# Expert FFN of an attention tile in two turns of the score ring, the first-stage chunks together and the output chunks together

## Chip, cores and metric

The kernel runs on one core of one Trainium2 chip. The metric is the device time of one execution in microseconds (us). Five engines work side by side and meet at semaphores: TensorE (PE, matrix products into the accumulator PSUM), VectorE (DVE), ScalarE (ACT), GpSimd (POOL) and SyncE (SP, which starts DMA transfers).

## What is computed

Two layers over x of 2048 tokens and 128 features. The first has a windowed attention and a ternary linear layer. The second, which the change concerns, adds to x a full attention with 16 heads of width 8 and a small expert FFN whose one expert is chosen for the whole input. Cut to that layer:

```
xn  = layernorm(x)                                  # (1, 2048, 128)
q, k, v = split(xn @ w_in.T + b_in)                 # 16 heads, width 8
att = softmax(einsum(q, k) * 8**-0.5, over keys)    # 2048 x 2048 per head
opt = (sum over keys of att) * v ...                # einsum 'blmh,blhd->blhd'
x1  = x + opt @ w_out.T + b_out
h   = relu(xn @ W1[e] + b1[e])                      # 128 -> 512
x   = x1 + h @ W2[e] + b2[e]                        # 512 -> 128
```

In that einsum v carries the query's index, so a row's weights only enter by their sum. The kernel still forms scores, row maxima, exponentials and sums, and no product of weights and values.

## The kernel before

The tokens are cut into 16 tiles of 128 queries (t = 0 to 15). Of a tile and a head the scores against all 2048 keys are formed in two halves of 1024 keys, so a tile has 32 halves (`HALVES`). A half fills two PSUM banks. PSUM has eight, so there are four pairs of banks, the ring (`BUFS` = 4): what stands at turn p of a tile uses pair p mod 4.

A half goes through three engines. TensorE writes it with two matmuls of 512 columns (`score_half`, L1205) once the pair is free (`wait_free`). VectorE takes the negated row maxima (`max_half`, L855). ScalarE takes the exponential with that bias and the row sums along with it (`exp_half`, L578), and its end counts `l_slots` up, which frees the pair for the half four turns later. Every engine works in the order of the turns.

A tile has 36 turns (`TURNS`): the 32 halves and, at the places that the table `OTHERS` gives, four turns of other work: A at 14, C at 20, B at 26, D at 32.
- A and B: two 128-wide chunks each of the FFN's first stage (`hidden`: TensorE L1296, then ScalarE's ReLU with the bias, L668, into `hT`).
- C and D: two chunks each of its second stage, as one accumulation of two matmuls (`expert_out`, L1305), then VectorE's addition to x1 (`add_ffn`, L997).
- The second bank of A's pair takes the replication of the previous tile's attention factor (`replicate`, L1284; VectorE multiplies it with v, `weigh`, L980). The second bank of B's pair takes its output projection (`attn_out`, L1289; VectorE adds it, `finish`, L988). After `finish` SyncE stores that tile.

VectorE also reduces the previous tile's 32 maxima behind turn 1 (`row_maxima`, L972), and ScalarE does a small exponential behind turn 3 (`combine_exp`, L658). Tile 0's first eight halves run in the first layer's last steps, turns 8 to 35 before the loop; its A waits for the expert's weights and its halves of the second 1024 keys wait for the last keys. Tiles 1 to 15 are a loop on each engine. All sizes and orders here are written by hand; no scheduler moves anything.

Of the kernel before, what the change touches and what calls it, by code (L numbers as in the profile page):

```python
# [8 lines left out]
ALU = mybir.AluOpType  # L9
ACT = mybir.ActivationFunctionType  # L10
# [3 lines left out]
P = 128  # L14
C = 128
# [9 lines left out]


NS, BUFS = 2, 4
OTHERS = {14: "A", 20: "C", 26: "B", 32: "D"}
HALVES = [(h, s) for s in range(NS) for h in range(H1)]
NC = len(HALVES)  # L30
TURNS = list(HALVES)
for _p in sorted(OTHERS):
    TURNS.insert(_p, OTHERS[_p])
AT = {v: k for k, v in OTHERS.items()}

EARLY = 8
EXPERTS, FF = 8, 512
FC = FF // P
# [10 lines left out]
def two_layers(nc, x, wq, wk, wv, wo, q_norm_w, k_norm_w, ffn_w, ln_gamma, ln_beta,  # L49
# [6 lines left out]
    with ExitStack() as ctx:  # L56
        def sb(name, shape, dt=F32):
            return ctx.enter_context(nc.sbuf_tensor(name, shape, dt))

        def sem(name):  # L60
            return ctx.enter_context(nc.semaphore(name))


        ps = ctx.enter_context(nc.psum_tensor("ps", [P, 8, 512], F32))
# [15 lines left out]
        w_outT = sb("w_outT", [P, C])  # L80
# [3 lines left out]
        c1T = sb("c1T", [P, FC])  # L84
# [47 lines left out]
        optT = sb("optT", [P, P])  # L132
# [74 lines left out]
        def later(t, n=0):  # L207

            return not isinstance(t, int) or t - n > 0

        def tok(t):
            return bass.ds(t * P, P)
# [260 lines left out]
        def _(act):  # L473
# [183 lines left out]
                act.wait_ge(comb, t * 5 + 1)  # L657
                act.activation(fT[:, 2, :], fT[:, 1, :], ACT.Exp).then_inc(comb_e, 1)  # L658

            def hidden(t, g):  # L660

                act.wait_ge(h_done, t * 2 + g + 1)
                if later(t):
                    act.wait_ge(ffn_done, t * 2)
                b = 2 * (AT["AB"[g]] % BUFS)
                for n in range(2):
                    f = 2 * g + n
                    last = act.activation(hT[:, f, :], ps[:, b, n * P:(n + 1) * P], ACT.Relu, bias=c1T[:, f:f + 1])  # L668
                last.then_inc(h_ready, 1)

            def attend(t, lagged, start=0):
                for p, turn in enumerate(TURNS):
                    if p < start:
                        continue
                    if isinstance(turn, tuple):
                        exp_half(t, turn, 2 * (p % BUFS))
                    if lagged and p == 3:
                        combine_exp(t - 1)
                    if turn in ("A", "B"):
                        hidden(t, "AB".index(turn))  # L680

            attend(0, False, EARLY)
            with act.Fori(1, T) as t:
# [5 lines left out]
        def _(dve):  # L689
# [293 lines left out]
            def finish(t):  # L983

                dve.wait_ge(o_done, t + 1)
                dve.wait_ge(ffn_added, (t + 1) * 2)
                xv = x1[:, bass.ds(t, 1), :].rearrange("p a c -> p (a c)")
                dve.tensor_tensor(xv, xv, ps[:, 2 * (AT["B"] % BUFS) + 1, 0:C], ALU.add).then_inc(o_ready, 1)  # L988

            def add_ffn(t, g):  # L990
                dve.wait_ge(ffn_done, t * 2 + g + 1)
                if g:
                    dve.wait_ge(ffn_added, t * 2 + 1)
                elif not later(t):
                    dve.wait_ge(biased, 2)
                xv = x1[:, bass.ds(t, 1), :].rearrange("p a c -> p (a c)")
                dve.tensor_tensor(xv, xv, ps[:, 2 * (AT["CD"[g]] % BUFS), 0:C], ALU.add).then_inc(ffn_added, 1)  # L997

            def maxima(t, lagged, start=0):
                for p, turn in enumerate(TURNS):  # L1000
                    if p < start:
                        continue
                    if isinstance(turn, tuple):
                        max_half(t, turn, 2 * (p % BUFS))
                    if lagged and p == 1:
                        row_maxima(t - 1)
                    if lagged and turn == "A":
                        weigh(t - 1)
                    if lagged and turn == "B":
                        finish(t - 1)  # L1010
                    if turn in ("C", "D"):
                        add_ffn(t, "CD".index(turn))

            maxima(0, False, EARLY)
            with dve.Fori(1, T) as t:
# [9 lines left out]
        def _(pe):  # L1025
# [49 lines left out]
            for j in range(2):  # L1075
                last = pe.matmul(ps[:, 6, C:2 * C], w_kv[:, j, :], w_kv[:, j, :], start=(j == 0), stop=(j == 1))
# [5 lines left out]
            for j in range(CH):  # L1082
                last = pe.transpose(ps[:, 4 + j // 4, (j % 4) * P:(j % 4 + 1) * P], wq_s[:, j, :], ident[:])
# [3 lines left out]
            for j in range(2, 4):  # L1087
                last = pe.transpose(ps[:, 6, j * P:(j + 1) * P], w_kv[:, j, :], ident[:])
# [197 lines left out]
            def attn_out(t):  # L1286

                pe.wait_ge(opt_ready, t + 1)
                pe.matmul(ps[:, 2 * (AT["B"] % BUFS) + 1, 0:C], optT[:], w_outT[:], start=True, stop=True  # L1289
                          ).then_inc(o_done, 1)  # L1290

            def hidden(t, g):

                for n in range(2):
                    f = 2 * g + n
                    last = pe.matmul(ps[:, 2 * (AT["AB"[g]] % BUFS), n * P:(n + 1) * P], w1e[:, f:FF:FC],  # L1296
                                     xn1T[:, tok(t)], start=True, stop=True)
                last.then_inc(h_done, 1)

            def expert_out(t, g):  # L1300

                pe.wait_ge(h_ready, t * 2 + g + 1)
                for n in range(2):
                    f = 2 * g + n
                    last = pe.matmul(ps[:, 2 * (AT["CD"[g]] % BUFS), 0:C], hT[:, f, :], w2e[:, f, :],  # L1305
                                     start=(n == 0), stop=(n == 1))
                last.then_inc(ffn_done, 1)

            def wait_free(p, t, first, lagged):

                q, s, lg = p - BUFS, t, lagged
                if first and q < EARLY:
                    if p % BUFS < 2:
                        pe.wait_ge(l_slots, EARLY - 1 + p % BUFS)
                    else:

                        pe.wait_ge(pTa_copied, 2 * T)
                        pe.wait_ge(pTd_copied, 2 * T)
                        pe.wait_ge(gate_step, 2)
                        pe.wait_ge(rem_ready, T)  # L1320
                    return
                if q < 0:
                    q, s, lg = q + len(TURNS), t - 1, True
                user = TURNS[q]
                if isinstance(user, tuple):
                    pe.wait_ge(l_slots, s * NC + (HALVES.index(user) + 1))
                elif user in "CD":
                    pe.wait_ge(ffn_added, s * 2 + (1 + "CD".index(user)))
                else:
                    pe.wait_ge(h_ready, s * 2 + (1 + "AB".index(user)))  # L1330
                    if lg:
                        pe.wait_ge(opt_ready if user == "A" else o_ready, s)

            def attend(t, first, lagged):
                for p, turn in enumerate(TURNS):
                    if first and p < EARLY:
                        continue
                    b = 2 * (p % BUFS)
                    wait_free(p, t, first, lagged)
                    if isinstance(turn, tuple):  # L1340
                        h, c = turn
                        if h % 8 == 0 and c == 0:
                            pe.wait_ge(q_in[h // 8], (t + 1) * 16)
                        if first and h == 0:
                            pe.wait_ge(kst_in[3], 48)
                        score_half(turn, b)

                    if turn == "A" and first:
                        pe.wait_ge(exp_in, 64)
                    if turn == "A" and lagged:  # L1350
                        replicate(t - 1)
                    if turn == "B" and lagged:
                        attn_out(t - 1)
                    if turn in ("A", "B"):
                        hidden(t, "AB".index(turn))
                    if turn in ("C", "D"):
                        expert_out(t, "CD".index(turn))

            attend(0, True, False)
            with pe.Fori(1, T) as t:  # L1360
# [47 lines left out]
```

## Time and profile before

| | us |
|---|---|
| median of 3 runs (906.97 to 907.85) | 907.21 |
| the profiled execution, its span | 907.1 |
| VectorE busy | 818.4 |
| TensorE busy | 813.0 |
| ScalarE busy | 795.6 |
| GpSimd busy | 185.9 |

The first layer fills the first 250 us or so, the second attention the rest. Busy times are of the whole span; a TensorE matmul's end is modelled, so the starts of its rows tell more than their ends. A wait shows as a gap on the engine that waits, and its releaser is inferred from semaphores.

### The profile page before, as it was taken

The page shows a single profiled execution, that of the slowest core. Times are in us where ns is not written, and L with a number is a line of the kernel's source. Part 1 is how long each engine was busy: PE and PEld are TensorE (multiplying, and loading weights), DVE is VectorE, ACT ScalarE, POOL GpSimd, SP SyncE. Part 2 cuts the span into 40 slices and gives each one's busy share as a digit, 9 for nine tenths or more (in the row PEclk, how much of TensorE's full clock was granted, in tenths as well). Part 3 has the DMA queues.
Part 4 walks back from the last instruction along what each step waited for, and adds up shares of the span by engine and source line. Part 5 has one row for each costly group of instructions (what it writes and reads, how often), then busy time and mean ns, then how long its engine had stood idle before and what let it go on. Part 6 is the DMA issues. An engine that isn't in the chain of part 4 may idle for free.

```text
span 907.1 us, 13693 instructions
## 1 busy us (share of the span) xinstructions
PE 813.0 (90%) x3255; PEld 344.4 (38%) x3255; DVE 818.4 (90%) x1161; ACT 795.6 (88%) x1868; POOL 185.9 (20%) x243
## 2 busy tenths in 40 slices
PE   5667999999976899999999999999999999999996
PEld 4556788778852222213122222212213122222212
DVE  6764999999986799999999999999999999999996
ACT  3883788777875799999999999999999999999996
POOL 4412554455442010110101101010110101101010
PEclk9997999999995555555555555555555555555555
DMA  6000113131314000000000000000000000000000
GB/s 169 1 1 1 28 27 48 26 61 26 48 35 84 8 5 12 0 12 7 4 12 0 12 7 4 7 4 12 0 12 7 4 12 0 12 7 4 12 0 6
DMA packets 45391, 16.69 MB, mean 18 GB/s; under 512 B 35383, under 2 KB 44988, under 8 KB 45244
## 3 DMA queue, kind: packets, MB, share of 16 engines
q1 hardware_dynamic: 45372, 16.47, 8.7%
q8 instruction: 8, 0.13, 0.1%
q14 instruction: 11, 0.09, 0.0%
HBM read 10.70 MB, written 5.77 MB: 18 GB/s over the span
## 4 chain that ended last, share of the span: by engine, by line
ACT 38%; issue 26%; PE 24%; DVE 7%; DMA 2%; SPq 1%; ACTq 1%; POOL 1%; DVEq 0%; POOLq 0%
ACT ps L578 24%; PE ps L1205 9%; ACT sp L560 9%; DVE lnm L855 5%; PE ps L1305 2%; PE ps L1182 2%; PE ps L1165 2%; PE ps L1153 2%; PE ps L1296 2%; PE ps L1289 1%; DMA xqf<-scr_k 1%; ACT pTs L475 1%; PE ps L1134 1%; ACT xkT L668 1%; PE ps L1197 1%
## 5 line engine op out<-in xcount | busy, mean ns | idle before, releaser
L855 DVE TENSOR_REDUCE lnm<-ps 128x1024 f32 (+1 forms) x512 | 587.1, 1214 | 29.1 <-PE ps L1205 24.9
L578 ACT ACTIVATE ps<-ps,lnm 128x1024 f32<-128x1024 f32 x512 | 556.9, 1088 | 26.3 <-DVE lnm L855 24.0
L1205 PE MATMUL ps<-kst,xnT 48*128 48x512 bf16 x768 | 411.4, 614 | 33.4 <-ACT ps L578 7.7
L1205 PEld LDWEIGHTS ps<-kst,xnT 48*128 48x128 bf16 x768 | 64.4, 108 | 390.9 <-ACT ps L578 347.6
L1205 PE MATMUL ps<-xqf,xnT 48*128 48x512 bf16 x256 | 161.3, 630 | 0.0
L444 POOL TENSOR_TENSOR fT<-fT,lnm 128x32 f32<-128x32 f32 x16 | 3.9, 246 | 490.0 <-ACT ps L578 490.0
L560 ACT ACTIVATE sp<-sp,z 128x128 f32<-128x128 f32 x256 | 99.0, 395 | 1.9 <-DVE z L834 1.7
L578 ACT ACTIVATION_READ_ACCUMULATOR ps<-ps,lnm (+1 forms) x512 | 99.5, 194 | 0.0
L405 POOL TENSOR_TENSOR sp<-sp,z 128x512 f32<-128x512 f32 x64 | 65.3, 1041 | 115.5 <-DVE z L843 115.5
L560 ACT ACTIVATION_READ_ACCUMULATOR sp<-sp,z 128x1 f32 x256 | 49.7, 194 | 0.0
L1134 PE MATMUL ps<-xqf,wqT 128*128 (+1 forms) x256 | 35.5, 296 | 10.8 <-POOL win L374 10.4
L1182 PE MATMUL ps<-pTs,vs 128*64 128x256 f32 x256 | 34.7, 390 | 10.3 <-ACT pTs L475 10.1
L341 POOL TENSOR_TENSOR fT<-fT,cst 128x16 f32<-128x16 f32 x15 | 43.6, 2908 | 1.2
L818 DVE TENSOR_TENSOR sp<-ps,biasm 128x512 f32<-128x512 f32 x64 | 41.0, 683 | 1.7 <-PE ps L1153 1.3
L1305 PEld LDWEIGHTS ps<-xkT 128*128 128x128 f32 x128 | 29.7, 323 | 31.8 <-ACT ps L578 31.0
L1305 PE MATMUL ps<-xkT 128*128 128x128 f32 x128 | 39.1, 461 | 2.9
L1296 PE MATMUL ps<-xn1T,xkT 128*128 (+1 forms) x128 | 36.8, 442 | 3.0 <-DMA outb<-in_L_ffn_b 3.0
L834 DVE TENSOR_REDUCE z<-sp 128x8 f32<-128x1024 f32 x32 | 38.7, 1210 | 0.1
L1134 PEld LDWEIGHTS ps<-xqf,wqT 128*128 128x128 f32 x256 | 32.6, 207 | 13.8 <-POOL win L374 10.9
L1153 PE MATMUL ps<-ks,qs 64*128 64x128 f32 x512 | 36.9, 284 | 0.7 <-DVE ks L888 0.3
L1205 PEld LDWEIGHTS ps<-xqf,xnT 48*128 48x128 bf16 x256 | 31.7, 124 | 13.8 <-issue 11.7
L1165 PE MATMUL ps<-ident,sp 128*128 128x128 f32 x256 | 35.9, 283 | 0.3 <-ACT xkT L475 0.3
(160 smaller groups left out, 723.2 us busy)
## 6 DMA issues: line engine op xcount, KB each, us to landing
xnT<-scr_q SPq DMA_DIRECT2D x32, 96.0 KB, 2.2
scr_k<-parts SPq DMA_DIRECT2D x16, 96.0 KB, 1.9
scr_q<-parts SPq DMA_DIRECT2D x16, 96.0 KB, 1.9
kst<-scr_k SPq DMA_DIRECT2D x3, 384.0 KB
xs<-in_L_attn_x SPq DMA_DIRECT2D x4, 256.0 KB, 3.1
biasm<-in_alibi SPq DMA_DIRECT2D x1, 1024.0 KB, 5.6
scr_q<-parts SPq DMA_DIRECT2D x16, 64.0 KB, 1.7
out<-x SPq DMA_DIRECT2D x16, 64.0 KB, 1.6
```

The lines of the kernel that those rows point to most:

```text
L341: return pool.tensor_tensor(o, i, cst[:, col:col + 1].broadcast_to([P, n]), ALU.pow)
L405: pool.tensor_tensor(sp[:, u, hs, :], sp[:, u, hs, :], z0[:, u, 2, hs].unsqueeze(2).broadcast_to([P, 4, P]), ALU.mult).then_inc(probs_read ...
L560: last = act.activation(sp[:, u, s, :], sp[:, u, s, :], ACT.Exp, bias=z0[:, u, 0, s:s + 1], accum_out=z0[:, u, 1, s:s + 1])
L578: act.activation(bank(b, 2), bank(b, 2), ACT.Exp, bias=col(lnm), accum_out=col(lz)).then_inc(l_slots, 1)
L855: dve.tensor_reduce(lnm[:, bass.ds(t, 1), i:i + 1].rearrange("p a b -> p (a b)"), bank(b, 2), AX.X, ALU.max, negate=True).then_inc(l_max, 1)
L1134: last = pe.matmul(qv[:, j // 4, j % 4 // 2, j % 2], wqT[:, j, :], xqT[:, tok(t)], start=True, stop=True)
L1153: last = pe.matmul(ps[:, 2 * h + r, (2 * b + a) * P:(2 * b + a + 1) * P], qs[rr, u, 4 * h + 2 * a + b, :], ks[rr, u, h, b, :], start=True, ...
L1165: last = pe.transpose(ps[:, 4 + r, s * P:(s + 1) * P], sp[:, u, 8 * h + 4 * r + s, :], ident[:])
L1182: last = pe.matmul(ps[r * HD:(r + 1) * HD, 6, b * 256:(b + 1) * 256], vs[:, u, b, g * HD:(g + 1) * HD], pTs[:, h, 4 * r + 2 * b:4 * r + 2 ...
L1205: last = pe.matmul(ps[:, b + n, :], qst[0:ROWS, h, :], rhs, start=True, stop=True)
L1296: last = pe.matmul(ps[:, 2 * (AT["AB"[g]] % BUFS), n * P:(n + 1) * P], w1e[:, f:FF:FC], xn1T[:, tok(t)], start=True, stop=True)
L1305: last = pe.matmul(ps[:, 2 * (AT["CD"[g]] % BUFS), 0:C], hT[:, f, :], w2e[:, f, :], start=(n == 0), stop=(n == 1))
```

## The change

The FFN of a tile takes two turns of the ring. Turn 14 (A) holds all four first-stage chunks in one bank, turn 26 (C) all four second-stage chunks as one accumulation of four matmuls. The projection of the previous tile moves with the turn at 26 and stands ahead of that accumulation, in the second bank of its pair. ScalarE applies four ReLUs in a row, and VectorE adds the FFN's result once. Turns 15 ("-") and 27 ("+") are empty: no engine does anything there, and a turn that would reuse their pair looks one round further back. There are still 36 turns and 32 halves, and the halves that stood behind 14 move by up to two places. The semaphores of the FFN count once per tile instead of twice.

```diff
-OTHERS = {14: "A", 20: "C", 26: "B", 32: "D"}
+OTHERS = {14: "A", 15: "-", 26: "C", 27: "+"}
...
-            def hidden(t, g):
-
-                act.wait_ge(h_done, t * 2 + g + 1)
+            def hidden(t):
+
+                act.wait_ge(h_done, t + 1)
                 if later(t):
-                    act.wait_ge(ffn_done, t * 2)
-                b = 2 * (AT["AB"[g]] % BUFS)
-                for n in range(2):
-                    f = 2 * g + n
-                    last = act.activation(hT[:, f, :], ps[:, b, n * P:(n + 1) * P], ACT.Relu, bias=c1T[:, f:f + 1])
+                    act.wait_ge(ffn_done, t)
+                b = 2 * (AT["A"] % BUFS)
+                for f in range(FC):
+                    last = act.activation(hT[:, f, :], ps[:, b, f * P:(f + 1) * P], ACT.Relu, bias=c1T[:, f:f + 1])
...
-                    if lagged and turn == "B":
+                    if lagged and turn == "C":
                         finish(t - 1)
-                    if turn in ("C", "D"):
-                        add_ffn(t, "CD".index(turn))
+                    if turn == "C":
+                        add_ffn(t)
...
-            def expert_out(t, g):
-
-                pe.wait_ge(h_ready, t * 2 + g + 1)
-                for n in range(2):
-                    f = 2 * g + n
-                    last = pe.matmul(ps[:, 2 * (AT["CD"[g]] % BUFS), 0:C], hT[:, f, :], w2e[:, f, :],
-                                     start=(n == 0), stop=(n == 1))
+            def expert_out(t):
+
+                pe.wait_ge(h_ready, t + 1)
+                for f in range(FC):
+                    last = pe.matmul(ps[:, 2 * (AT["C"] % BUFS), 0:C], hT[:, f, :], w2e[:, f, :],
+                                     start=(f == 0), stop=(f == FC - 1))
                 last.then_inc(ffn_done, 1)
...
                 q, s, lg = p - BUFS, t, lagged
+                if q >= 0 and TURNS[q] in ("-", "+"):
+                    q -= BUFS
...
                     b = 2 * (p % BUFS)
+                    if turn in ("-", "+"):
+                        continue
                     wait_free(p, t, first, lagged)
...
-                    if turn == "B" and lagged:
-                        attn_out(t - 1)
-                    if turn in ("A", "B"):
-                        hidden(t, "AB".index(turn))
-                    if turn in ("C", "D"):
-                        expert_out(t, "CD".index(turn))
+                    if turn == "A":
+                        hidden(t)
+                    if turn == "C":
+                        if lagged:
+                            attn_out(t - 1)
+                        expert_out(t)
```

The order of TensorE at turn 14 in the loop, before: the replication (`frep`), two chunks (`xn1T`, `xkT` holds the expert's weights), then the two score matmuls of turn 15 (`kst` and `xnT` hold keys and queries).

```order
L1283 ISA
L1284 MATMUL ps<-ident,frep 128x128
L1296 ISA
L1296 MATMUL ps<-xn1T,xkT 128x128 x2
L1326 REGISTER_ALU
L1205 MATMUL ps<-kst,xnT 128x512 x2
```

After, at the same place; the last row is turn 16's.

```order
L1280 ISA
L1281 MATMUL ps<-ident,frep 128x128
L1292 ISA
L1292 MATMUL ps<-xn1T,xkT 128x128 x4
L1323 REGISTER_ALU
L1202 MATMUL ps<-kst,xnT 128x512 x2
```

Two chunks have moved up to this place, and one turn of the ring passes without scores.

TensorE at turn 26 in the loop, before: the projection, two first-stage chunks, then the scores of turn 27 (`xqf` holds the last keys).

```order
L1289 MATMUL ps<-w_outT,optT 128x128 [waits opt_ready,l_slots]
L1296 MATMUL ps<-xn1T,xkT 128x128 x2
L1326 REGISTER_ALU
L1205 MATMUL ps<-kst,xnT 128x512 [waits l_slots]
L1205 MATMUL ps<-xqf,xnT 128x512
```

After: the projection, the four output chunks, then the scores of turn 28.

```order
L1286 MATMUL ps<-w_outT,optT 128x128 [waits opt_ready,l_slots]
L1300 MATMUL ps<-xkT 128x128 [waits h_ready]
L1300 MATMUL ps<-xkT 128x128 x3
L1323 REGISTER_ALU
L1202 MATMUL ps<-kst,xnT 128x512 [waits l_slots]
L1202 MATMUL ps<-xqf,xnT 128x512
```

The output chunks of turns 20 and 32 stand here now, and the first-stage chunks are gone to turn 14.

VectorE at turn 26, after; before, the first of the two sums stood here alone and each of the other two additions behind turns 20 and 32.

```order
L987 REGISTER_ALU
L987 TENSOR_TENSOR x<-x,ps 128x128
L990 REGISTER_ALU
L994 ISA
L994 TENSOR_TENSOR x<-x,ps 128x128
L853 REGISTER_ALU
L854 ISA
L854 TENSOR_REDUCE lnm<-ps 128x1
```

The sum with the projection and the one addition of the FFN follow each other between the maxima of turns 25 and 28.

## Rows read from the trace of the kernel before

**Rows 1.** Page: busy us (share of the span) and instructions of each engine.

```profile
PE 813.0 (90%) x3255; PEld 344.4 (38%) x3255; DVE 818.4 (90%) x1161; ACT 795.6 (88%) x1868; POOL 185.9 (20%) x243
```

**Rows 2.** Stretches: length, busy us by engine (instructions), granted clock, DMA share, GB/s.

```profile
267.00:269.00 2.00, 2.00 (x14) 1.01 (x10) 1.25 (x2) 1.17 (x4) 0.00 (x0) 1.00 0.00 0
360.00:900.00 540.00, 508.65 (x1154) 131.05 (x1154) 521.70 (x516) 523.88 (x963) 56.99 (x70) 0.50 0.03 6
652.20:660.30 8.10, 7.96 (x20) 2.83 (x20) 7.49 (x9) 7.49 (x15) 0.00 (x0) 0.50 0.08 20
```

**Rows 3.** Chain that ended last: start us, us, what; turn 33 one tile earlier.

```profile
625.04 1.24 DVE lnm L855
```

**Rows 4.** Timeline of VectorE, one tile: start us, us, engine, line, operation [idle before].

```profile
639.85 4.61 DVE L855 TENSOR_REDUCE lnm<-ps 128x1024 f32 x4
...
645.07 5.75 DVE L855 TENSOR_REDUCE lnm<-ps 128x1024 f32 x5 [0.42 <-PE ps L1205]
...
651.15 5.75 DVE L855 TENSOR_REDUCE lnm<-ps 128x1024 f32 x5
656.82 0.27 DVE L988 TENSOR_TENSOR x<-x,ps 128x128 f32 x1
657.70 5.75 DVE L855 TENSOR_REDUCE lnm<-ps 128x1024 f32 x5 [0.61 <-PE ps L1205]
...
663.76 5.75 DVE L855 TENSOR_REDUCE lnm<-ps 128x1024 f32 x5
...
669.52 13.65 DVE L855 TENSOR_REDUCE lnm<-ps 128x1024 f32 x12
```

**Rows 5.** Timeline of TensorE, same tile: turns 14 and 15, 26 and 27, 32 and 33.

```profile
642.54 0.47 PE L1284 MATMUL ps<-ident,frep 128*128 128x128 f32 x1 [0.18 <-ACT ps L578]
642.80 1.16 PE L1296 MATMUL ps<-xn1T,xkT 128*128 x4
643.90 2.56 PE L1205 MATMUL ps<-kst,xnT 48*128 48x512 bf16 x5
...
654.89 0.80 PE L1289 MATMUL ps<-w_outT,optT 128*128 128x128 f32 x2
655.48 1.12 PE L1296 MATMUL ps<-xn1T,xkT 128*128 x4
656.53 0.60 PE L1205 MATMUL ps<-kst,xnT 48*128 48x512 bf16 x1
...
661.45 1.22 PE L1305 MATMUL ps<-xkT 128*128 128x128 f32 x4
...
662.60 0.60 PE L1205 MATMUL ps<-kst,xnT 48*128 48x512 bf16 x1
```

**Rows 6.** Timeline of TensorE, 661.85 to 662.10: turn 32 to its third record.

```profile
661.45 1.01 PE L1305 MATMUL ps<-xkT 128*128 128x128 f32 x3
```

**Rows 7.** Timeline of ScalarE, same tile: turns 13 and 14, 29 and 33.

```profile
644.60 1.09 ACT L578 ACTIVATE ps<-ps,lnm 128x1024 f32<-128x1024 f32 x1
...
645.70 0.62 ACT L668 ACTIVATE xkT<-ps,c1T 128x128 f32<-128x128 f32 x2
...
661.31 1.09 ACT L578 ACTIVATE ps<-ps,lnm 128x1024 f32<-128x1024 f32 x1
...
665.12 1.09 ACT L578 ACTIVATE ps<-ps,lnm 128x1024 f32<-128x1024 f32 x1 [0.34 <-DVE lnm L855]
```

**Rows 8.** Timeline of VectorE, tile 0 from turn 17 to tile 1's turn 2.

```profile
299.47 3.48 DVE L855 TENSOR_REDUCE lnm<-ps 128x1 f32<-128x1024 f32 x3 [4.50 <-PE ps L1205]
...
321.02 9.13 DVE L855 TENSOR_REDUCE lnm<-ps 128x1024 f32 x8
```

**Rows 9.** Timelines of TensorE and VectorE, 268.3 to 269.1: an early half.

```profile
268.41 0.60 PE L1205 MATMUL ps<-kst,xnT 48*128 48x512 bf16 x2
...
269.05 1.22 DVE L855 TENSOR_REDUCE lnm<-ps 128x1 f32<-128x1024 f32 x1 [0.71 <-PE ps L1205]
```

More of the change, by code:

```diff
@@ L985, in finish, with add_ffn @@
                 dve.wait_ge(o_done, t + 1)
-                dve.wait_ge(ffn_added, (t + 1) * 2)
+                dve.wait_ge(ffn_added, t + 1)
                 xv = x1[:, bass.ds(t, 1), :].rearrange("p a c -> p (a c)")
[L988 to L994, printed above, removed]
+                dve.tensor_tensor(xv, xv, ps[:, 2 * (AT["C"] % BUFS) + 1, 0:C], ALU.add).then_inc(o_ready, 1)
+            def add_ffn(t):
+                dve.wait_ge(ffn_done, t + 1)
+                if not later(t):
                     dve.wait_ge(biased, 2)
                 xv = x1[:, bass.ds(t, 1), :].rearrange("p a c -> p (a c)")
-                dve.tensor_tensor(xv, xv, ps[:, 2 * (AT["CD"[g]] % BUFS), 0:C], ALU.add).then_inc(ffn_added, 1)
+                dve.tensor_tensor(xv, xv, ps[:, 2 * (AT["C"] % BUFS), 0:C], ALU.add).then_inc(ffn_added, 1)
             def maxima(t, lagged, start=0):
@@ L1288, in attn_out, with hidden @@
                 pe.wait_ge(opt_ready, t + 1)
-                pe.matmul(ps[:, 2 * (AT["B"] % BUFS) + 1, 0:C], optT[:], w_outT[:], start=True, stop=True
+                pe.matmul(ps[:, 2 * (AT["C"] % BUFS) + 1, 0:C], optT[:], w_outT[:], start=True, stop=True
                           ).then_inc(o_done, 1)
-            def hidden(t, g):
-                for n in range(2):
-                    f = 2 * g + n
-                    last = pe.matmul(ps[:, 2 * (AT["AB"[g]] % BUFS), n * P:(n + 1) * P], w1e[:, f:FF:FC],
+            def hidden(t):
+                for f in range(FC):
+                    last = pe.matmul(ps[:, 2 * (AT["A"] % BUFS), f * P:(f + 1) * P], w1e[:, f:FF:FC],
                                      xn1T[:, tok(t)], start=True, stop=True)
                 last.then_inc(h_done, 1)
-            def expert_out(t, g):
-                pe.wait_ge(h_ready, t * 2 + g + 1)
-                for n in range(2):
-                    f = 2 * g + n
-                    last = pe.matmul(ps[:, 2 * (AT["CD"[g]] % BUFS), 0:C], hT[:, f, :], w2e[:, f, :],
-                                     start=(n == 0), stop=(n == 1))
+            def expert_out(t):
+                pe.wait_ge(h_ready, t + 1)
+                for f in range(FC):
+                    last = pe.matmul(ps[:, 2 * (AT["C"] % BUFS), 0:C], hT[:, f, :], w2e[:, f, :],
+                                     start=(f == 0), stop=(f == FC - 1))
                 last.then_inc(ffn_done, 1)
@@ L1326, in wait_free @@
                     pe.wait_ge(l_slots, s * NC + (HALVES.index(user) + 1))
-                elif user in "CD":
-                    pe.wait_ge(ffn_added, s * 2 + (1 + "CD".index(user)))
                 else:
-                    pe.wait_ge(h_ready, s * 2 + (1 + "AB".index(user)))
+                    pe.wait_ge(h_ready if user == "A" else ffn_added, s + 1)
                     if lg:
@@ L1351, in attend @@
                         replicate(t - 1)
-                    if turn == "B" and lagged:
-                        attn_out(t - 1)
-                    if turn in ("A", "B"):
-                        hidden(t, "AB".index(turn))
-                    if turn in ("C", "D"):
-                        expert_out(t, "CD".index(turn))
+                    if turn == "A":
+                        hidden(t)
+                    if turn == "C":
+                        if lagged:
+                            attn_out(t - 1)
+                        expert_out(t)
             attend(0, True, False)
```

## Prediction

> **What bounds the kernel now.** I read four views, from wide to narrow.
>
> The page's busy times come first: TensorE (PE), VectorE (DVE) and ScalarE (ACT) are all about 90% busy [rows 1], so shares alone don't name the limit. The table of stretches shows that the second attention runs at a granted clock of 0.50, TensorE's lower level of 1.2 GHz [rows 2]. One tile there lasts 663.76 - 625.04 = 38.72 us [rows 3, 4].
>
> VectorE's timeline of one tile decides. Maxima come back to back: a run of 12 takes 13.65 us and one of 5 takes 5.75, so one step is (13.65 - 5.75) / 7 = 1.13 us [rows 4]. Thirty-two of them make 36.16 us. The rest of the tile lies at five places, each found from the starts of two runs less the steps between. I write m13 for the start of the maximum of turn 13, e13 for its exponential, s13 for its scores.
> - Turn 14 (A): m13 = 639.85 + 3 x 1.13 = 643.24, m15 = 645.07; beyond one step 0.70.
> - Turn 20 (C): m19 = 649.59, m21 = 651.15; 0.43.
> - Turn 26 (B): m25 = 655.67, m27 = 657.70; 0.90.
> - Turn 32 (D): m31 = 662.22, m33 = 663.76; 0.41.
> - The row maxima behind turn 1: m1 = 668.28, m2 = 669.52; 0.11.
>
> Together 2.55, and 36.16 + 2.55 = 38.71, the measured tile. So VectorE paces the stage, and a tile loses time where VectorE waits for scores. ScalarE follows 1.36 us behind (m33 at 663.76, e33 at 665.12) [rows 4, 7].
>
> Why it waits at D, where TensorE's side work is small: turn 33 uses the banks of turn 29. e29 starts at 661.31; the scores of 33 start at 662.60, 1.29 later; the maximum starts 1.16 after that [rows 4, 5, 7]. From maximum to exponential to scores to the next maximum in the same bank a buffer so needs 1.36 + 1.29 + 1.16 = 3.81 us. Four steps are 4.52, so normally there is slack. With one turn of the four taken by other work only three steps (3.39) cover it, and the missing 0.42 is what C and D show. At B it is TensorE's queue instead: s27 starts 656.53 - 654.89 = 1.64 after the output projection began [rows 5], and 1.17 later VectorE starts.
>
> **The change part by part.** The four visits become two, each followed by an empty turn.
>
> *The two visits that go.* C at 20 and D at 32 become score turns: -0.43 and -0.41 per tile. A and B are priced anew: -0.70 and -0.90.
>
> *Turn 14, now with four chunks, 15 empty.* The next scores are turn 16's. They need e12's end and TensorE free.
> - By the ring: m12 = 642.11, e12 = 643.47, s16 = 644.76.
> - By TensorE: the replication and two chunks take 643.90 - 642.54 = 1.36 [rows 5]. Two chunks more are four records. The expert matmul's records follow each other at 1.22 - 1.01 = 0.21 us [rows 5, 6], so +0.85, and s16 = 644.75.
>
> Both agree. With 1.17 to the maximum, m16 = 645.93. That is 645.93 - 643.24 - 1.13 = 1.56 beyond a step. ScalarE's biases are hidden: two ReLUs take 0.62 from 645.70 [rows 7], four at most 1.24, until 646.94, while e16 can't start before 645.93 + 1.36 = 647.29. If that cover were gone they would cost up to 0.62.
>
> *Turn 26, now the output projection and four output chunks, 27 empty.* The next scores are turn 28's.
> - By the ring: m24 = 654.54, e24 = 655.90, s28 = 657.19.
> - By TensorE: the projection and two matmuls take 1.64 from 654.89 today, two more 0.85: s28 = 657.38. The trace has no group of four. From below the ring's 657.19 bounds it. From above I take each output pair at its whole 662.60 - 661.45 = 1.15 [rows 5], behind a projection of 655.48 - 654.89 = 0.59: 657.78. I take 657.38, since the rows of consecutive records give 0.21 each.
>
> So m28 = 658.55, and 658.55 - 655.67 - 1.13 = 1.75 (bounds 1.56 and 2.15). For A the upper bound is made alike: a second pair at its whole 643.90 - 642.80 = 1.10 instead of 0.85 gives 1.80.
>
> *VectorE's additions.* One of two expert additions goes. The other and the sum with the projection stand behind m25 now. They take about 0.28 each (the sum: 0.27 [rows 4]), so they end by 657.38 + 0.55 = 657.93, ahead of m28; the wait that they sit in hides them. Were there no wait, they'd cost 0.28.
>
> *What queues behind the new waits.* Turn 18 reuses A's banks and waits for all four ReLUs: 646.94 at the latest, so m18 would be possible at about 648.2, just where two steps from m16 put it (648.19). Nothing is added, but there is no reserve. Turns 19 and 31 wait on turns 11 and 23, long done. SyncE's queue reads queries by counts of finished score halves, which stay the same, and its store still follows turn 26; I cost both at nothing, since they are covered by whole turns.
>
> *Sum per tile.* 36.16 + 1.56 + 1.75 + 0.11 = 39.58 against 38.71: +0.87. Fifteen looped tiles: +13.05.
>
> *Tile 0* has no projection and waits for keys before its later turns. From the maximum at 299.47 to that at 321.02 are 18 steps, 20.34 us; 1.21 over, 0.11 of it the row maxima [rows 8]. So B, C and D cost 1.10 there. The one visit left costs the ring's 1.56: +0.46. A lies ahead of the wait for keys, and the program's tail is untouched.
>
> Total +13.5. The profiled span is 907.1, the median 907.21, so the two stand together within 0.1: **920.7 us**.
>
> **A rule against this.** Between 652.20 and 660.30 TensorE is busy for 7.96 of 8.10 us and the clock stays at 0.50; in the first layer, from 267 to 269, it is 1.00 [rows 2]. The Trainium skill, TensorE: Matmul & The Clock Gate, section "Why this matters for your kernels", says that keeping TensorE continuously busy brings its clock from the lower to the upper level. By that rule the denser visit at turn 26 could lift the clock; the trace speaks against it so far, since the dense stretch quoted did not. What it would do is the second rival below.
>
> **The rivals.**
> 1. *The empty turns buy slack, and a visit costs what a visit costs.* C and D differ by only 0.02, as fixed prices would. Then A stays at 0.70, and the second visit costs 0.43 + 0.49 for the projection's excess over a visit (B's 0.90 less 0.41): 1.62 instead of 2.44, -0.82 per tile, -12.3 in 15 tiles; tile 0 goes from 1.10 to 0.43, -0.7; together 894.1. It is decided by whether turn 16's scores can start before e12 ends. Against it: both ring waits today fit 3.81 less three steps, and in the new order only turn 13 lies between 12 and 16.
> 2. *TensorE's clock rises.* At 1.00 two score matmuls start at 268.41 and VectorE at 269.05, 0.64 instead of 1.16 [rows 9]. The ring then needs 3.29, and each visit costs 3.29 - 2 x 1.13 = 1.03. If it held throughout: 2.06 + 0.11 against 2.55, -0.38 per tile, -5.7, tile 0 -0.1: 901.3. If only the second visit gained: 1.56 + 1.03 + 0.11, +0.15 per tile: about 909.3. This is the rival on the other side; it decides from the granted clock alone. Against it: 0.50 through 540 us and in the dense stretch [rows 2].
> 3. *The turns behind the gaps are late too.* Turn 18 has no reserve, and turn 17 waits for e13 with none either (e13 = 644.60 [rows 7], +1.29 +1.16 = 647.05; m16 + 1.13 = 647.06). If each slips by 0.15 to 0.2, 0.3 to 0.4 per tile come on top: 925.2 to 926.7.
>
> That the change does not do what it says is ruled out by the order shown above: the two groups and the skipped turns stand there.
>
> **How the numbers follow.** Forecast 0.80, rival 3 0.10, rival 1 0.04, rival 2 0.06 (half of it below 905, half near 909). The forecast's own range comes from its unknown sizes: with C at the ring's 1.56, +0.68 per tile, 10.2 + 0.46, 917.9; with both upper bounds, +0.64 on the forecast's tile, 9.6 more, 930.3. The range of 914 to 930 holds these and rival 3, and leaves rivals 1 and 2 out. A measurement of this kernel tells about 0.2%, 1.8 us, from no change. Faster: rival 1 and the held clock, 0.07. Within 0.2%: part of the partial clock, 0.03. Slower: 0.90.
>
> **What would show it.** In the trace of the changed kernel one tile lasts 39.6 us. VectorE's timeline has two gaps instead of four: about 1.6 beyond a step behind turn 13 and 1.75 behind turn 25, with the maxima of the other turns at 1.13. s16 starts about 1.3 after e12; TensorE's work at turn 26 lasts near 2.5. The clock reads 0.50. I would be wrong if the clock reads 1.00 anywhere in that stage, if m16 comes earlier than 3.8 after m12, or if four chunks in a row cost far from 0.43 each.

## The result, and the profile after

The changed kernel took 921.11 us (median of 4, 919.78 to 921.49) beside 907.14 for the kernel before (4 runs): a ratio of 1.0147, 95% interval 1.0133 to 1.0162. It is slower by 14.0 us, where 13.5 was forecast. Its profiled execution took 921.49 us with a span of 919.7.

The page's busy times and the stretch of the second attention are the counterparts of [rows 1, 2]. The first line is busy us, share of the span and instructions by engine; the second is length, busy us by engine (PE, PEld, DVE, ACT, POOL), granted clock, DMA share, GB/s.

```profile
PE 815.1 (89%) x3255; PEld 334.2 (36%) x3255; DVE 813.8 (88%) x1145; ACT 793.2 (86%) x1868; POOL 185.6 (20%) x243
...
360.00:900.00 540.00, 503.89 (x1131) 120.57 (x1131) 506.55 (x490) 510.93 (x944) 56.87 (x70) 0.50 0.03 6
```

TensorE has the same 3255 instructions, VectorE 16 fewer (one addition in each of 16 tiles). In the same 540 us VectorE worked 506.55 us where it had 521.70, and the clock is the same 0.50. So VectorE and ScalarE got no more to do: they wait more.

VectorE's timeline of one tile is the counterpart of [rows 4]. Columns: start, us, engine, line, operation, tiles, shape, count, and in brackets its idle time before and what ended it.

```profile
639.43 11.39 DVE L854 TENSOR_REDUCE lnm<-ps 128x1024 f32 x10
...
652.37 11.40 DVE L854 TENSOR_REDUCE lnm<-ps 128x1024 f32 x10 [1.36 <-PE ps L1202]
...
664.42 0.29 DVE L994 TENSOR_TENSOR x<-x,ps 128x128 f32 x1 [0.46 <-PE ps L1300]
665.37 11.40 DVE L854 TENSOR_REDUCE lnm<-ps 128x1024 f32 x10 [0.66 <-PE ps L1202]
...
676.78 13.65 DVE L854 TENSOR_REDUCE lnm<-ps 128x1024 f32 x12
...
716.39 5.73 DVE L854 TENSOR_REDUCE lnm<-ps 128x1024 f32 x5
```

Two gaps stand where four were. The first run of ten ends with m13 = 639.43 + 9 x 1.13 = 649.60, and m16 is 652.37: 1.64 beyond a step. The second ends with m25 = 662.54, and m28 is 665.37: 1.70. The third ends with m1 of the next tile at 675.54, and m2 at 676.78 is 0.11 beyond a step, behind the row maxima. With the 36.16 of 32 steps that is 39.61, and the tile measures 716.39 - 676.78 = 39.61, against 38.72 before [rows 3, 4]. Place by place: A 0.70 to 1.64, C 0.43 away, B 0.90 to 1.70, D 0.41 away, together +0.90.

TensorE's timeline at the two visits is the counterpart of [rows 5]:

```profile
648.90 0.47 PE L1281 MATMUL ps<-ident,frep 128*128 128x128 f32 x1 [0.18 <-ACT ps L578]
...
651.19 2.66 PE L1202 MATMUL ps<-kst,xnT 48*128 48x512 bf16 x5
...
661.77 0.79 PE L1286 MATMUL ps<-w_outT,optT 128*128 128x128 f32 x2
662.35 1.92 PE L1300 MATMUL ps<-xkT 128*128 128x128 f32 x8
664.20 0.60 PE L1202 MATMUL ps<-kst,xnT 48*128 48x512 bf16 x1
```

and ScalarE's over the same time is the counterpart of [rows 7]:

```profile
647.57 1.09 ACT L578 ACTIVATE ps<-ps,lnm 128x1024 f32<-128x1024 f32 x1
...
649.83 1.09 ACT L578 ACTIVATE ps<-ps,lnm 128x1024 f32<-128x1024 f32 x1
...
652.06 1.13 ACT L667 ACTIVATE xkT<-ps,c1T 128x128 f32<-128x128 f32 x4
...
653.74 1.09 ACT L578 ACTIVATE ps<-ps,lnm 128x1024 f32<-128x1024 f32 x1 [0.55 <-DVE lnm L854]
...
662.77 1.09 ACT L578 ACTIVATE ps<-ps,lnm 128x1024 f32<-128x1024 f32 x1
```

At turn 14 TensorE's side work takes 651.19 - 648.90 = 2.29 us. The ring would let s16 start at e12 + 1.29 = 649.83 + 1.29 = 651.12. At turn 26 the work takes 664.20 - 661.77 = 2.43, and the ring says 662.77 + 1.29 = 664.06. So the two limits still lie within 0.07 and 0.14 of each other, and this trace alone can't tell which one costs the time. The experiments had to part them.

The second limit is not TensorE's alone. The side work of turn 14 writes the banks of turn 10, and it starts 648.90 - 647.57 = 1.33 after e10. From m10 to m16 that makes 1.36 + 1.33 + 2.29 + 1.18 = 6.16, less four steps of 4.52 the gap of 1.64. So the steps between the engines are part of both limits.

### The profile page after: what moved, and what is told of

Its sections match the earlier page's. It is cut to its first block, busy times and chain, and to the rows that moved or that the text cites. A ratio compares the mean times of both kernels' runs of the same rounds, so it can differ in the third digit from the quotient of the medians.

```text
span 919.7 us, 13540 instructions
## 1 busy us (share of the span) xinstructions
PE 815.1 (89%) x3255; PEld 334.2 (36%) x3255; DVE 813.8 (88%) x1145; ACT 793.2 (86%) x1868; POOL 185.6 (20%) x243
## 4 chain that ended last, share of the span: by engine, by line
ACT 42%; issue 26%; PE 20%; DVE 7%; DMA 2%; SPq 1%; POOL 1%; ACTq 1%; DVEq 0%; POOLq 0%
ACT ps L578 28%; ACT sp L560 9%; DVE lnm L854 4%; PE ps L1202 4%; PE ps L1292 3%; PE ps L1300 3%; PE ps L1179 2%; PE ps L1150 2%; PE ps L1162 2%; PE ps L1286 1%; DMA xqf<-scr_k 1%; PE ps L1131 1%; ACT pTs L475 1%; PE ps L1281 1%; DVE yTs L726 1%
## 5 line engine op out<-in xcount | busy, mean ns | idle before, releaser
L1202 PE MATMUL ps<-kst,xnT 48*128 48x512 bf16 x768 | 415.7, 611 | 44.2 <-ACT ps L578 11.6
L1202 PEld LDWEIGHTS ps<-kst,xnT 48*128 48x128 bf16 x768 | 61.6, 108 | 443.0 <-ACT ps L578 389.9
L1292 PE MATMUL ps<-xn1T,xkT 128*128 (+1 forms) x128 | 33.7, 444 | 1.8 <-DMA outb<-in_L_ffn_b 1.8
L882 DVE COPY qs<-ps 128x1024 f32<-128x1024 f32 x16 | 19.5, 1222 | 16.7 <-PE ps L1131 14.5
L1194 PE MATMUL ps<-woT,yTs 128*128 128x128 f32 x256 | 31.3, 275 | 3.3 <-DVE rem L958 3.3
```

What stands on the lines that cost most here:

```text
L1202: last = pe.matmul(ps[:, b + n, :], qst[0:ROWS, h, :], rhs, start=True, stop=True)
L1292: last = pe.matmul(ps[:, 2 * (AT["A"] % BUFS), f * P:(f + 1) * P], w1e[:, f:FF:FC], xn1T[:, tok(t)], start=True, stop=True)
```

## The experiments

Three theories account for the tile's 39.61 us so far. *Ring*: two adjacent turns without scores let the ring of four buffers run dry, whatever is done in them. *Work*: the doubled side work on TensorE delays the scores. *Gap*: only an empty turn right beside a visit hurts; without it each of four places costs 0.42. The first rival of the prediction, by which empty turns buy slack, is answered by the same runs.

### Apart or adjacent: the empty turns moved

From the changed kernel, the empty turns go from behind the visits to where C and D were. Turn 0 of the next tile would now reuse the empty turn 32, so the wait looks round the tile's end:

```diff
-OTHERS = {14: "A", 15: "-", 26: "C", 27: "+"}
+OTHERS = {14: "A", 20: "-", 26: "C", 32: "+"}
 ...
-                if q >= 0 and TURNS[q] in ("-", "+"):
+                if TURNS[q % len(TURNS)] in ("-", "+"):
```

> Edit: the two empty turns move away from the visits, to turns 20 and 32; the work of the visits at 14 and 26 stays. Ring theory (a gap is set by the later of two things: 3.81 us from a maximum to the next one in the same banks, and TensorE's queue at the visit): the visits keep 1.63 and 1.69 us, since their work of 2.29 and 2.43 us is as late as the ring was, and each lone empty turn, though nothing is done in it, costs 0.42. Tile 39.61 + 0.84 = 40.45 us, total 934.5. Rival, work theory (gaps come from TensorE's side work alone): empty turns cost nothing, tile 39.61, total 921. Rival, gap theory (only the empty turn beside a visit hurts): four places of 0.42, tile 37.95, total 895.

Measured: 933.36 us, ratio 1.0279 (1.0262 to 1.0296); slower still by 12. VectorE's timeline of a tile of it:

```profile
643.06 13.66 DVE L854 TENSOR_REDUCE lnm<-ps 128x1024 f32 x12
...
658.27 5.75 DVE L854 TENSOR_REDUCE lnm<-ps 128x1024 f32 x5 [1.36 <-PE ps L1202]
...
664.32 5.75 DVE L854 TENSOR_REDUCE lnm<-ps 128x1024 f32 x5 [0.30 <-PE ps L1202]
...
671.67 5.75 DVE L854 TENSOR_REDUCE lnm<-ps 128x1024 f32 x5 [0.66 <-PE ps L1202]
...
677.71 5.75 DVE L854 TENSOR_REDUCE lnm<-ps 128x1024 f32 x5 [0.29 <-PE ps L1202]
```

Each run of five spans four steps, 4.52. Behind turn 20, in which nothing at all is done, VectorE is late by 664.32 - 658.27 - 4.52 - 1.13 = 0.40; behind turn 32 by 0.39. That is what C and D cost in the kernel before (0.43, 0.41): it was the price of a missing turn, not of its matmuls. The two visits cost 1.65 and 1.70 here too, although no empty turn stands beside them. So the side work of 2.29 and 2.43 us, started when its own banks come free, gives this gap without an empty turn beside it. That the ring gives it too, where the empty turn stands beside the visit, isn't yet shown.

### Half the work, the turns as they are

From the changed kernel, two of four chunks are computed at each visit; the other half of the FFN is left out:

```diff
-                for f in range(FC):
+                for f in range(2):
 ...
-                                     start=(f == 0), stop=(f == FC - 1))
+                                     start=(f == 0), stop=(f == 1))
```

> Edit: the changed kernel with only two of the four chunks in each visit; the other two of either stage are left out on TensorE and ScalarE, so the FFN is half computed. The empty turns stay beside the visits. Ring theory: the next scores still wait for the exponential four turns back, with one step between; both visits cost 1.56, tile 39.39, total 918. Work theory: the visits fall to what turns 14 and 26 cost in the kernel before, 0.70 and 0.90, tile 37.87, total 895. Gap theory: as the ring theory.

Measured: 917.93 us, ratio 1.0112 (1.0095 to 1.0129). VectorE's timeline:

```profile
638.98 9.13 DVE L854 TENSOR_REDUCE lnm<-ps 128x1024 f32 x8
...
649.56 11.41 DVE L854 TENSOR_REDUCE lnm<-ps 128x1024 f32 x10 [1.25 <-PE ps L1202]
...
662.39 11.41 DVE L854 TENSOR_REDUCE lnm<-ps 128x1024 f32 x10 [1.03 <-PE ps L1202]
```

Turn 14: 649.56 - (638.98 + 7 x 1.13) - 1.13 = 1.54; turn 26: 662.39 - (649.56 + 9 x 1.13) - 1.13 = 1.53. The ring's 1.56 was expected, 0.70 and 0.90 if the work decided. With half the matmuls gone, only 0.10 and 0.17 of the two gaps go. Together the two runs show a tie: either cause alone holds the scores back by about 1.55 to 1.7 us, and taking away one leaves the other.

### One half of the change at a time

The next two make one half of the change each. The first, from the kernel before, does all first-stage chunks at turn 14 and leaves 20, 26 and 32 with C, B's projection and D:

```diff
-                    if turn in ("A", "B"):
-                        hidden(t, "AB".index(turn))
+                    if turn == "A":
+                        hidden(t, 0)
 ...
```

> Edit: the kernel before with one part of the change, all four first-stage chunks at turn 14; turn 26 keeps only the projection, turns 20 and 32 their output chunks, no turn is empty. Ring theory with TensorE's queue: turn 14 costs 1.63 even without an empty turn beside it, since its work lasts 2.29 us; turns 20, 26 and 32 cost 0.42 each (26 falls from 0.90); with 0.11 for the row maxima tile 39.16, total 914. Gap theory: 0.42 at each of four places, tile 37.95, total 895.

Measured: 913.81 us, ratio 1.0065 (1.0048 to 1.0082); tile 711.01 - 671.85 = 39.16, as the ring theory with TensorE's queue expected. VectorE's timeline:

```profile
639.47 6.87 DVE L854 TENSOR_REDUCE lnm<-ps 128x1024 f32 x6
...
647.89 5.75 DVE L854 TENSOR_REDUCE lnm<-ps 128x1024 f32 x5 [1.35 <-PE ps L1204]
...
653.96 5.75 DVE L854 TENSOR_REDUCE lnm<-ps 128x1024 f32 x5
...
660.00 5.75 DVE L854 TENSOR_REDUCE lnm<-ps 128x1024 f32 x5
```

Turn 14 costs 1.64 with no empty turn behind it. C keeps its 0.42, and B without its chunks falls from 0.90 to 660.00 - 653.96 - 5.65 = 0.39, the price of a missing turn.

The second, from the changed kernel, takes the first stage back into two visits, at 14 and 20. All output chunks and the projection stay at 26, and 32 is empty:

```diff
-OTHERS = {14: "A", 15: "-", 26: "C", 27: "+"}
+OTHERS = {14: "A", 20: "B", 26: "C", 32: "-"}
 ...
```

> Edit: the kernel before with the other part, all four output chunks behind the projection at turn 26; two first-stage chunks each at turns 14 and 20; turn 32 empty, with no empty turn beside a visit. Ring theory with TensorE's queue: 0.70 at 14, 0.42 at 20, 1.70 at 26 by its work of 2.43 us, 0.42 at the empty 32; with 0.11 tile 39.51, total 920. Work theory: the empty turn costs nothing, tile 39.09, total 914. Gap theory: 0.42 at each place, tile 37.95, total 895.

Measured: 921.77 us, ratio 1.0151 (1.0134 to 1.0168); tile 39.58. VectorE's timeline:

```profile
652.12 5.75 DVE L855 TENSOR_REDUCE lnm<-ps 128x1024 f32 x5 [0.42 <-PE ps L1203]
658.28 5.75 DVE L855 TENSOR_REDUCE lnm<-ps 128x1024 f32 x5 [0.41 <-PE ps L1203]
...
665.62 5.75 DVE L855 TENSOR_REDUCE lnm<-ps 128x1024 f32 x5 [0.66 <-PE ps L1203]
671.67 5.75 DVE L855 TENSOR_REDUCE lnm<-ps 128x1024 f32 x5 [0.29 <-PE ps L1203]
```

The empty turn 32 costs 671.67 - 665.62 - 5.65 = 0.40 a third time, and the full visit at 26 costs 665.62 - 658.28 - 5.65 = 1.69. Turn 20, now with two first-stage chunks, costs 0.51, where 0.42 was expected. So this half of the change, with one empty turn standing alone, costs as much as the whole. The gap theory gave 895 for this run, for the first and for the one before; all three are slower than the kernel before. It is down, and so is the work theory, by which an empty turn costs nothing.

### The kernel before once more

> The kernel before, unchanged, in a second profile: how far the front part (up to the first maximum of tile 0 with the last keys, 299.47 us in the first profile) and the time outside the span differ from one execution to the next. Theory of the sum (only the looped tiles differ): the tile stays at 38.72 and what differs between profiles lies ahead of the loop, by about 1 us. Rival: the front part is the same in every execution of a kernel, and the 1.0 us that the changed kernel's profile was ahead there belongs to the change.

Measured: 907.75 us (10 runs), ratio 1.0003 (0.9994 to 1.0012). Its profiled execution took 907.81 with a span of 906.0: 1.8 us lie outside the span, as in the changed kernel (921.49 and 919.7). Tile 0's first maximum behind the wait for the last keys starts at 297.99, where [rows 8] have 299.47 for the same point: a spread of 1.5 us between executions, ahead of the stage.

### A faster clock: scores over 128 rows

The second rival of the prediction, a clock that rises, did not come of itself. To see what it would be worth, the score matmuls of the second attention contract over 128 rows instead of 48; the queries' added rows are zero, so that the scores are the same. More keys are then loaded ahead of the stage.

```diff
 ...
-            def score_half(turn, b):
+            def score_half(turn, b, k=ROWS):
 ...
-                    last = pe.matmul(ps[:, b + n, :], qst[0:ROWS, h, :], rhs, start=True, stop=True)
+                    last = pe.matmul(ps[:, b + n, :], qst[0:k, h, :], rhs, start=True, stop=True)
 ...
```

On the kernel before:

> Edit: the kernel before, but the score matmuls of the looped tiles contract over all 128 rows instead of 48; the added rows of the queries are zero, those of the keys hold other finite keys, so the scores are the same. It asks whether the granted clock of TensorE in this stage follows from what it is given, and whether the ring theory holds at the other level. If the clock stays at 0.50: the same time, 907 to 910 (more DMA ahead of the loop). If it rises to 1.00: scores to maximum take 0.64 instead of 1.16 us, the ring needs 3.29, less than the 3.39 that three steps cover, so single visits cost almost nothing beyond TensorE's work at half its length: 0.1 to 0.2 us a place, tile 36.5 to 37, total 873 to 882. Work theory at 1.00: gaps halve, tile 37.5, total 889.

Measured: 898.10 us, ratio 0.9899 (0.9882 to 0.9915). The stretch of the stage:

```profile
360.00:900.00 540.00, 345.92 (x1146) 103.67 (x1172) 526.13 (x528) 528.33 (x979) 58.10 (x74) 0.91 0.03 7
```

VectorE's timeline, from turn 15 to turn 31:

```profile
642.92 5.75 DVE L872 TENSOR_REDUCE lnm<-ps 128x1024 f32 x5 [0.31 <-PE ps L1222]
648.78 5.74 DVE L872 TENSOR_REDUCE lnm<-ps 128x1024 f32 x5
654.64 5.74 DVE L872 TENSOR_REDUCE lnm<-ps 128x1024 f32 x5
```

The clock's mean is 0.91, not 0.50. Turns 20, 26 and 32 now cost about 0.21 each (654.64 - 648.78 - 5.65), and no idle time stands there: it is VectorE's own small operation. With the ring at the 3.29 worked out from [rows 9], three steps (3.39) cover it. The tile is 37.48 instead of 38.72, where 36.5 to 37 was expected. Three things were missed. The small operations, once hidden in the waits, now count, about 0.2 a visit. Turn 14 still waits, 0.31 ahead of 642.92, and costs 37.48 - 36.16 - 3 x 0.21 - 0.11 = 0.58: from 641 to 643 the clock is 0.50, at the other three visits (645 to 661) it is 1.00. And the row maxima of the first looped tile start at 330.02, where the kernel before has 320.93: SyncE's queue issues the first queries behind the added key loads, at 261.95 instead of 251.93. 15 x 1.24 less 9.1 is 9.5, and 907.75 - 898.10 is 9.65.

On the changed kernel:

> Edit: the changed kernel with the same 128 rows. If the clock stays at 0.50: 921 to 924. If it rises to 1.00: by the ring theory a visit with an empty turn beside it leaves two steps, 2.26 us, for a ring of 3.29, so it still costs 1.03; two visits and 0.11 make 38.3 a tile, total 901, and the distance to the kernel before with 128 rows grows from 0.9 to 1.3 to 1.8 us a tile. Work theory at 1.00: the gaps halve with TensorE's work, 0.8 each, tile 37.9, total 895.

Measured: 918.43 us, ratio 1.0120 (1.0103 to 1.0137).

VectorE's timeline of two tiles of it:

```profile
654.95 11.40 DVE L871 TENSOR_REDUCE lnm<-ps 128x1024 f32 x10 [0.83 <-PE ps L1219]
667.78 11.40 DVE L871 TENSOR_REDUCE lnm<-ps 128x1024 f32 x10 [0.59 <-PE ps L1219]
...
694.30 11.40 DVE L871 TENSOR_REDUCE lnm<-ps 128x1024 f32 x10 [1.25 <-PE ps L1219]
706.70 11.40 DVE L871 TENSOR_REDUCE lnm<-ps 128x1024 f32 x10 [0.61 <-PE ps L1219]
```

and the stretches around its first two visits, columns as above:

```profile
651.80:655.00 3.20, 2.79 (x11) 2.19 (x11) 2.37 (x4) 3.20 (x6) 0.00 (x0) 1.00 0.00 0
664.50:668.00 3.50, 3.40 (x13) 2.21 (x14) 2.55 (x5) 3.19 (x6) 0.00 (x0) 0.52 0.07 19
```

At a clock of 1.00 a visit costs 1.12 (before 654.95) or 1.10 (706.70 - 694.30 - 10.17 - 1.13), near the ring's 1.03; at 0.52 it costs 667.78 - 654.95 - 10.17 - 1.13 = 1.53, and it costs 1.55 before 694.30, where the clock is 0.61 from 691.0 to 694.5; the changed kernel has 1.64 and 1.70. The expectation had the upper level throughout, tile 38.3; the tile is 38.92, and its row maxima start as late as in the run before, at 330.08. So the change costs 918.43 - 898.10 = 20.3 us under these conditions, more than 14.0: with the shorter ring a lone missing turn makes no wait, while a pair still costs 3.29 less two steps.

The late start was then taken out on the kernel before, with the third and last quarters' added rows loaded behind the first queries. SyncE's loop over the quarters is written out for it. The lines that differ from the first of the two runs are:

```diff
-                fill_keys(q, kq)
+                if q < 2:
+                    fill_keys(q, kq)
 ...
             fill_keys(NQ - 1, kst3)
+            fill_keys(2, kst[:, 2])
```

> Edit: the kernel before with score matmuls over 128 rows in the looped tiles, as in the earlier run, but the transfers that fill the added rows for the last two quarters of the keys stand behind the last quarter's own keys in SyncE's queue. In the earlier run they stood ahead of the first queries and the loop began about 9 us late (row maxima of tile 0 at 330.0 instead of 320.9). If that place was the cause, the loop starts at 320 to 324 and the total is 898.1 less 6 to 9, 889 to 892. If the fills cost by their bytes wherever they stand, 896 to 900.

Measured: 892.18 us, ratio 0.9835 (0.9821 to 0.9848). The row maxima start at 321.50, as expected, and the stage's clock is 0.90 (360 to 880).

### The loops written out

Tile 0, which is written out in all kernels, ran its ring faster than the loop does (below). So the tile loops of four engines were written out too, on both kernels and on the last one:

```diff
-            with pe.Fori(1, T) as t:
+            for t in range(1, T):
 ...
```

> Edit: the kernel before with the loops over tiles 1 to 15 written out on TensorE, VectorE, ScalarE and GpSimd, so that every wait is against a constant and no register is computed ahead of it; order and work are the same. It asks what the 3.81 us of the ring is made of: in tile 0, which is written out, the changed kernel's turn 28 had 1.25 + 1.26 + 1.07 = 3.58 where the loop has 1.36 + 1.29 + 1.16. Ring theory with hops lengthened by register arithmetic: turns 20 and 32 fall from 0.42 to 0.19, 14 and 26 by about 0.3 each, tile 37.6, total 891. Rival (the hops are the engines' own, tile 0 differs by its place): 38.72 and 907.

Measured: 896.85 us, ratio 0.9876 (0.9861 to 0.9891); tile 700.04 - 662.04 = 38.00, where 37.6 and 891 were expected. VectorE's timeline of it:

```profile
662.04 13.66 DVE L855 TENSOR_REDUCE lnm<-ps 128x1 f32<-128x1024 f32 x12
...
675.99 5.75 DVE L855 TENSOR_REDUCE lnm<-ps 128x1 f32<-128x1024 f32 x5
...
681.92 5.75 DVE L855 TENSOR_REDUCE lnm<-ps 128x1 f32<-128x1024 f32 x5
...
688.41 5.75 DVE L855 TENSOR_REDUCE lnm<-ps 128x1 f32<-128x1024 f32 x5 [0.54 <-PE ps L1205]
```

ScalarE's exponential of turn 22, and TensorE's timeline at turn 26:

```profile
684.31 1.09 ACT L578 ACTIVATE ps<-ps,lnm 128x1024 f32<-128x1024 f32 x1
...
685.70 0.79 PE L1289 MATMUL ps<-w_outT,optT 128*128 128x128 f32 x2
...
687.34 0.60 PE L1205 MATMUL ps<-kst,xnT 48*128 48x512 bf16 x1
```

C falls to 681.92 - 675.99 - 5.65 = 0.28 and D to 0.22, since the ring is shorter; no idle time is left there, so the rest is VectorE's own addition. Turn 14 falls from 0.70 to 675.99 - 662.04 - 11 x 1.13 - 1.13 = 0.39, with nearly the same work on TensorE (1.32, 1.36 before): the work starts behind e10, so the shorter steps help a visit too. B only falls from 0.90 to 0.84. Its work lasts 687.34 - 685.70 = 1.64, as in [rows 5], and it starts 685.70 - 684.31 = 1.39 after e22, where the kernel before has 654.89 - 653.63 = 1.26; that takes back most of the gain. Why this one step grew stays open. The estimate of 0.6 for B was the miss.

> Edit: the changed kernel with the same loops written out. Ring theory: 3.58 less the two steps is 1.32 at turn 14, and 1.39 at turn 26 by TensorE's work; tile 39.0, total 912; the distance to the kernel before, written out as well, grows. Rival (register arithmetic plays no part): 39.61 and 921.

Measured: 912.98 us, ratio 1.0049 (1.0033 to 1.0064); tile 711.99 - 672.88 = 39.11, with 1.33 at turn 14 and 1.51 at turn 26, where 1.32 and 1.39 were expected. The change costs 912.98 - 896.85 = 16.1 us in this form.

> Edit: the kernel before with 128-row score matmuls (late fills) and the loops written out. The ring then has slack at every single visit, and what is left of a tile are VectorE's steps, its four small operations at about 0.2 each and the row maxima: 37.0 to 37.1, against 37.5 with the loop; total 892.2 less 6 to 7, 885 to 886. Rival (register arithmetic plays no part): 892.

Measured: 888.22 us, ratio 0.9772 (0.9755 to 0.9789), the fastest of all: the kernel before, its loops written out, its scores over 128 rows and the late loads. The stretch of its stage:

```profile
360.00:880.00 520.00, 330.27 (x1158) 100.25 (x1156) 519.15 (x519) 519.66 (x967) 56.88 (x70) 0.96 0.03 7
```

VectorE's timeline, from turn 2 of one tile to turn 2 of the next:

```profile
658.66 13.65 DVE L874 TENSOR_REDUCE lnm<-ps 128x1 f32<-128x1024 f32 x12
...
695.74 13.65 DVE L874 TENSOR_REDUCE lnm<-ps 128x1 f32<-128x1024 f32 x12
```

Its tile is 37.08, and VectorE is busy for 519.15 of 520 us. Of the 0.92 beyond 36.16 each visit has about a fifth of a microsecond, VectorE's own small operations. The waits for scores are gone. The tile is as expected; the total is 2 to 3 us above the 885 to 886 expected. At the loop's start TensorE waits 4.92 us for a DMA before 321.46, where the run with the late loads has 2.58: a difference of that size, between single executions.

## Why the prediction was right, and where it was off

- **What bounds the stage: right.** The 32 steps of 1.13 stand unchanged in every kernel, and every difference between tiles lies in the gaps between them.
- **Turn 14: right, 0.08 low.** 1.64 against 1.56. TensorE's work is 2.29 where 1.36 + 0.85 = 2.21 was taken; two more matmuls cost 0.93 instead of 0.85. The ring forecast is 0.07 early against the trace, so the work comes last by that little.
- **Turn 26: right, 0.05 high.** 1.70 against 1.75, work 2.43 against 2.49, inside the bounds of 1.56 and 2.15.
- **Both agree: right, and what made the sum sturdy.** Half the work left 1.54 and 1.53 (the ring's 1.56); the work without adjacent empty turns left 1.64 to 1.70. To win anything, both would have to get shorter. The prediction set TensorE's queue against the ring; the queue has the ring's steps in it, as shown above, and shorter steps cut both (1.64 to 1.33 at turn 14 in the written-out kernel).
- **What was costed at nothing: right.** The four ReLUs end at 652.06 + 1.13 = 653.19 and ScalarE then idles 0.55 until e16. VectorE's last addition ends at 664.71, before m28 at 665.37. Turn 18 is not late: the run of ten from 652.37 has no break. So rival 3 fell.
- **Rival 1 (empty turns buy slack): fell.** An empty turn with nothing in it cost 0.40, 0.39 and 0.40 in three places, and m16 starts 652.37 - 648.47 = 3.90 after m12, not earlier than the ring's 3.81.
- **Rival 2 (the clock rises): fell.** 0.50 over the whole stage, also at the visits, where TensorE is busy for 2.30 of 2.30 us (648.9 to 651.2) and 2.40 of 2.40 (661.8 to 664.2), its ends modelled.
- **Per looped tile:** +0.89 against +0.87.
- **Tile 0: mis-sized.** The sum had +0.46 there. These rows of the changed kernel are VectorE's timeline of tile 0:

```profile
298.47 9.14 DVE L854 TENSOR_REDUCE lnm<-ps 128x1 f32<-128x1024 f32 x8 [4.57 <-PE ps L1202]
...
320.25 13.65 DVE L854 TENSOR_REDUCE lnm<-ps 128x1024 f32 x12
```

  and these are of all engines from 304 to 311:

```profile
306.51 1.09 ACT L578 ACTIVATE ps<-ps,lnm 128x1024 f32<-128x1024 f32 x1
...
307.77 0.60 PE L1202 MATMUL ps<-kst,xnT 48*128 48x512 bf16 x1 [0.19 <-ACT ps L578]
...
308.84 2.36 DVE L854 TENSOR_REDUCE lnm<-ps 128x1 f32<-128x1024 f32 x2 [0.93 <-PE ps L1202]
```

  From the first maximum behind the wait for the last keys (the 17th half in both kernels; turn 18 here, 17 before) to turn 2 of tile 1 are 320.25 - 298.47 = 21.78 us, 21.55 before: +0.23. The term took the loop's ring of 3.81 for a part of the program that isn't in the loop. There m24 is at 298.47 + 6 x 1.13 = 305.25, e24 at 306.51, s28 at 307.77, m28 at 308.84: 1.26 + 1.26 + 1.07 = 3.59, and the visit costs 3.59 - 2 x 1.13 = 1.33, not 1.56.
- **Span and median "within 0.1": wrong, at no cost.** 1.8 us lie outside every span, so the profiled execution of before, with a span of 907.1, would have taken about 908.9 (an estimate), above the median. The difference of spans is 919.7 - 907.1 = 12.6: the stage begins 1.0 earlier (298.47 against 299.47, inside the 1.5 that two executions of the kernel before differ by), tile 0 gives +0.23 and 15 tiles +13.35. The medians, free of that, differ by 13.97.
- **The range: a slip.** Both upper bounds give 930.3, which the range of 914 to 930 was said to hold. Nothing hung on it.

## What to carry to other kernels

Where buffers go round in a ring, work out the round trip from one tile's timelines and set it against the steps that cover it: here 3.81 us of round trip against 4.52 of steps leaves 0.71, so one turn taken out costs 0.42 (0.39 to 0.43 measured, with little work in it or none) and two next to each other 1.56 (1.54 and 1.53 measured, with half the work). A gap behind a small piece of side work may be the price of its place in the ring, and gathering such work in fewer places then costs more, as here, not less. A shorter round trip is a way out that the runs show; side work that takes no turn was not tried. Where two limits are within 0.1 us of each other, an experiment that removes one leaves the other standing: remove each alone, and expect a gain only from what shortens both.

## What the hardware showed that was not expected

- **Steps between engines are shorter in written-out code.** From maximum to exponential to scores to maximum, start to start: 1.36 + 1.29 + 1.16 in the loop, 1.26 + 1.26 + 1.07 in the written-out tile 0; with all tiles written out, TensorE to VectorE takes 1.07 and VectorE to ScalarE 1.26 as well, while ScalarE to TensorE at turn 26 takes 1.39. Writing out the loops took 1.2% off the kernel before (896.85 us). Whether it is the waits' operands, which are registers in the loop, or other instructions of the loop was not parted.
- **The granted clock followed the rows that the score matmuls contract over.** With the same number of columns, 48 rows ran at 0.50 through 540 us with TensorE busy for 508.65 of them [rows 2]; 128 rows, 80 of them with zero queries, had means of 0.91, 0.90 and 0.96 on the kernel before. The runs show that it happens, not why; in the changed kernel with 128 rows one visit had 1.00 and the next 0.52.
- **VectorE and ScalarE are level in the fastest kernel.** TensorE is busy for 330.27 of 520 us, VectorE for 519.15 and ScalarE for 519.66. Where ScalarE catches up behind two ReLUs, exponentials start 1.09 apart (675.04 and 676.13 on its timeline), against VectorE's step of 1.13. So faster maxima alone could win at most about 0.04 a step, 1.3 us of a tile's 37.08, before ScalarE sets the pace (an estimate; no run tried it).
